# Projections spread among the maxima, routing weights of the second half read from DRAM, fewer stack transfers, and x on two queues

## The diff under test

- The projections of groups 1 and 2 and the second half of the values were after the 16th maximum; now two projections lie after the 8th and the 12th maximum, and the second half of the values and the projections of group 2 after the 16th, all ahead of the first score. The modulation's matmuls stand beside other maxima. Four matmuls whose result nobody reads ("fillers") follow the first two projections, three the last.
- In the second chunk of the first expert layer there is no routing matmul. The routing weights are transposed in float32, stored to DRAM, and read back as rows that are spread over partitions, up to three steps ahead.
- One transfer stacks the halves of key and query of a head's part together: 48 transfers rather than 96.
- ScalarE starts the transfer of the row of maxima that it has copied; SyncE did.
- The second half of x is loaded by SyncE's queue rather than ScalarE's. GpSimd's first loads wait for x, and the bulk of the modulation's weights waits for GpSimd's loads.

```diff
-VALUES_AT = 1
+AFTER = {1: [("values", 0)], 7: [("project", 1, 0)], 11: [("project", 1, 1)], 15: [("values", 1), ("project", 2, 0),
+                                                                             ("project", 2, 1)],
+         31: [("project", 3, 0), ("project", 3, 1)]}
+AHEAD = 3
+BESIDE = (2, 4, 5, 6, 8, 9, 10, 12, 13, 14)
 FIRST, RATE = 7 * HG - 2, 11
...
+        wT = wt_place[0:E0, 0:CH]
+        routing_d = nc.dram_tensor("routing_d", (E0, CH), F32).ap()
+        onehot = sb("onehot", [P, E0 * I0 // 2 + E1 * P // 2])
+        wbc = onehot[:, 0:E0 * I0 // 2].rearrange("p (a t) -> p a t", a=AHEAD)
+        onehot = onehot[0:3 * E0]
         pick0 = onehot[:, 0:E0 * I0 // 2].bitcast(BF16)
...
+        def key_and_query(g, i, k):
+
+            a16 = arena[i * QK:(i + 1) * QK, :].bitcast(F16)
+            key = O_SRCK // 2 + (2 * g + (0, 1, 0)[k]) * S
+            apart = O_CTX // 2 + (2 * g + (1, 1, 0)[k]) * S - key
+            return a16[:, key:key + 2 * apart].rearrange("p (o n) -> p o n", o=2)[:, :, 0:S]
...
         for m in range(MAXIMA):
             slots.append(("maximum", m))
-            if m == VALUES_AT:
-                slots.append(("values", 0))
-            if m == UNITS - 1:
-                slots += [("project", 1, 0), ("project", 1, 1), ("values", 1), ("project", 2, 0), ("project", 2, 1)]
-            if m == 2 * UNITS - 1:
-                slots += [("project", 3, 0), ("project", 3, 1)]
-        ROW0 = slots.index(("project", 1, 0))
-        BEFORE = slots.index(("project", 2, 0))
+            slots += AFTER.get(m, [])
+        ROW0 = slots.index(("values", 1))
+        BEFORE = slots.index(("maximum", UNITS))
...
-            sp.wait_ge(ld_x[NC - 1], 16)
+            sp.dma_start(x[:, CT:NT, :], a["x"][CH:S, :].rearrange("(n p) d -> p n d", p=P)).then_inc(ld_x[1], 16)
+            sp.wait_ge(ld_up, 3 * 16)
             sp.dma_start(wmod[:, 0, :, 2 * D:6 * D], a["wmod0"][:, :, 2 * D:6 * D]).then_inc(ld_mod[1], 16)
             sp.dma_start(wmod[:, 1], a["wmod1"]).then_inc(ld_mod[2], 16)
-
-            def load_stack(g, h):
-
-                for st, src, halves in ((kst, srck, (0, 1, 0)), (qst, srcq, (0, 0, 1))):
-                    for k in range(3):
-                        if halves[k] == h:
-                            for i in range(HG):
-                                sp.dma_start(st[k * QK:(k + 1) * QK, g, i, :],
-                                             src[i * QK:(i + 1) * QK, g, h, :]).then_inc(stack_ld[g], 16)
-
-            def load_row(h):
-
-                q, g = divmod(h, G)
-                sp.wait_ge(mT_ready, h + 1)
-                sp.dma_start(qst[96:97, g, :, q * CH:(q + 1) * CH], mT).then_inc(mrow_ld, 16)
+            for dst, src in ((bd[:, :], a["bd"]), (bd8[:, :], a["bd8"])):
+                sp.dma_start(dst, src).then_inc(ld_const, 16)
+
+            def load_stack(g, k):
+
+                for i in range(HG):
+                    sp.dma_start(stacks[k * QK:(k + 1) * QK, g, :, i, :],
+                                 key_and_query(g, i, k)).then_inc(stack_ld[g], 16)
...
                 load_stack(g, 0)
                 sp.wait_ge(lo_done, 4 * (g + 1))
                 load_stack(g, 1)
+                load_stack(g, 2)
                 if g == 0:
 
                     sp.wait_ge(row_copied, 3)
                     sp.dma_start(mod[:, :, :].rearrange("p l m -> p (l m)")[:, 4:16],
                                  mod_row).then_inc(ld_modcols, 16)
-                if g in (0, 2):
-                    load_row(g // 2)
-            for h in range(2, HALVES):
-                if h == G + 1:
-                    load_sums(0)
-                load_row(h)
-                if h == HALVES - 2:
-                    load_reciprocals(0)
-
+
+            load_sums(0)
+            load_reciprocals(0)
             load_sums(1)
             load_reciprocals(1)
             sp.wait_ge(w_split, PAIRS0 + PAIRS1)
             sp.dma_start(bkv, a["bkv1"]).then_inc(ld_bkv, 16)
+
+            sp.wait_ge(wT_ready, NC)
+            sp.dma_start(routing_d, wT).then_inc(st_routing, 16)
+            sp.wait_ge(st_routing, 16)
+            sp.wait_ge(moe[0]["wb_ready"], NF0)
+            for j in range(NF0):
+                if j >= AHEAD:
+                    sp.wait_ge(moe[0]["wgu_done"], NF0 + j - AHEAD + 1)
+                e0, e1 = j * P // I0, (j * P + P - 1) // I0
+                cut = e1 * I0 - j * P
+                for p0, p1, e in ((0, cut, e0), (cut, P, e1)):
+                    sp.dma_start(wbc[p0:p1, j % AHEAD, :],
+                                 routing_d[e:e + 1, :].to_broadcast([p1 - p0, CH])).then_inc(ld_wbc[j % AHEAD], 16)
...
-            for dst, src in ((wd[:, :, :], a["wd"]), (b81[0:LK, :], a["b81"]), (pe81, a["pe81"])):
+            v.memset(vals[:, :, :], 1.0).then_inc(pool_init, 1)
+
+            pool.wait_ge(ld_x[0], 16)
+            for dst, src in ((wd[:, :, :], a["wd"]), (b81[0:LK, :], a["b81"])):
                 pool.dma_start(dst, src).then_inc(ld_wd, 16)
+            pool.wait_ge(ld_x[1], 16)
+            pool.dma_start(pe81, a["pe81"]).then_inc(ld_wd, 16)
...
         def _(act):
-            def load_x(c):
-                act.dma_start(x[:, c * CT:(c + 1) * CT, :],
-                              a["x"][c * CH:(c + 1) * CH, :].rearrange("(n p) d -> p n d", p=P)).then_inc(ld_x[c], 16)
-
-            load_x(0)
+            act.dma_start(x[:, 0:CT, :], a["x"][0:CH, :].rearrange("(n p) d -> p n d", p=P)).then_inc(ld_x[0], 16)
             act.dma_start(ident[:, :], a["ident"]).then_inc(ld_ident, 16)
-            load_x(1)
-            for dst, src in ((bd[:, :], a["bd"]), (bd8[:, :], a["bd8"])):
-                act.dma_start(dst, src).then_inc(ld_const, 16)
...
                                      ACT.Copy).then_inc(mT_ready, 1)
+                q, g = divmod(h, G)
+                act.wait_ge(mT_ready, h + 1)
+                act.dma_start(qst[96:97, g, :, q * CH:(q + 1) * CH], mT).then_inc(mrow_ld, 16)
...
+                if n == 1:
+                    act.wait_ge(moe[0]["wb_ready"], NF0)
+                    nc.scalar.activation(wT, bank[7][0:E0, 0:CH], ACT.Copy).then_inc(wT_ready, 1)
+                    return
+                if n == 2:
+                    act.wait_ge(st_routing, 16)
                 nc.scalar.activation(w3T[0:3 * n_exp, lo:lo + nt * P],
                                      bank[7][0:3 * n_exp, 0:nt * P // 2].bitcast(BF16), ACT.Copy).then_inc(wT_ready, 1)
...
                 empty_slot(e)
-                if slots[e] == ("values", 0):
-                    for k in range(3):
+                if slots[e][0] == "maximum" and slots[e][1] in BESIDE[KT - 1::KT]:
+
+                    k = BESIDE.index(slots[e][1]) // KT
+                    if k < 3:
...
+                if slots[e] == ("project", 0, 1):
+                    keep_clock(up16[0][:, 0, :], 2, 4)
                 if e == ROW0:
 
                     pe.wait_ge(const_ready, 1)
                     pe.wait_ge(row_copied, 3)
                     pe.wait_ge(gate_raw, 2)
                     max_transposes(0)
+                if slots[e] == ("project", 2, 1):
+                    keep_clock(up16[0][:, 0, :], 3, 3)
...
                 for t in range(nt):
+                    if n == 1:
+                        ins = nc.tensor.transpose(bank[7][0:n_exp, t * P:(t + 1) * P], prob[:, t, 0:n_exp], ident[:, :])
+                        continue
...
                 def routing(c, j):
 
+                    if c:
+                        return
                     if l == 1:
-                    if c * nf + j >= 1:
-                        pe.wait_ge(s["wgu_done"], c * nf + j)
+                    if j >= 1:
+                        pe.wait_ge(s["wgu_done"], j)
                     mm(bank[5][:, 0:w], pick, w3T[0:rows, c * w:(c + 1) * w], start=True,
                        stop=True).then_inc(s["wb_ready"], 1)
...
-                step(v.tensor_tensor(pr, pr, over(1, n_exp, nt), ALU.mult))
+                ins = v.tensor_tensor(pr, pr, over(1, n_exp, nt), ALU.mult)
+                if n == 1:
+                    ins.then_inc(route_ready, 1)
+                    return
+                step(ins)
                 for k in range(3):
...
-                        dve.wait_ge(s["wb_ready"], tau + 1 - (0, NSH)[l])
+                        weight = bank[5][:, 0:w]
+                        if c:
+                            dve.wait_ge(ld_wbc[j % AHEAD], 2 * 16 * (j // AHEAD + 1))
+                            weight = wbc[:, j % AHEAD, :]
+                        else:
+                            dve.wait_ge(s["wb_ready"], tau + 1 - (0, NSH)[l])
                         dve.wait_ge(s["u_read"], tau + 1 - (0, NSH)[l])
-                        v.tensor_tensor(wgu[:, e, 0:w], bank[5][:, 0:w], gu[:, e, 0:w],
+                        v.tensor_tensor(wgu[:, e, 0:w], weight, gu[:, e, 0:w],
                                         ALU.mult).then_inc(s["wgu_done"], 1)
```

(15 more changed lines are left out.)

## What the kernel has to compute

```python
h = layernorm(x) * (1 + ca) + sa
c_kv, c_q = h @ W_DKV + b_DKV, h @ W_DQ + b_DQ                # 64 latents
k = [c_kv @ W_UK + b_UK, (h @ W_KR + b_KR) * pe]              # 16 heads of 16 + 16
q = [c_q @ W_UQ + b_UQ, (h @ W_QR + b_QR) * pe]
attn = softmax(q @ k.T / 4);  ctx = attn @ (c_kv @ W_UV + b_UV)
x = x + ga * (ctx @ W_O + b_O)
h = layernorm(x) * (1 + cb) + sb
w = top8(softmax(h @ gate_w.T)), normalised                   # 32 experts of 96
x = x + gb * sum_e w[:, e] * ((silu(h @ Wg[e]) * (h @ Wu[e])) @ Wd[e])
```

## Baseline

| | before |
|---|---|
| time, median of 3 runs | 586.22 us (580.67 to 590.69) |
| the profiled execution | 590.75 us; span of its slowest core, core 0, 588.7 us |
| spans of the eight cores in it | 573.6 to 588.7 us |
| mean granted TensorE clock of each core | 0.92 (core 0) to 0.961 (core 7) |
| busy, share of core 0's span | TensorE 93%, VectorE 63%, ScalarE 46%, GpSimd 29% |
| chain that ended last | TensorE 76%, VectorE 15%, DMA 3%, issue 3%, ScalarE 2% |

### Profiler output for the unedited kernel

How to read it: one execution, slowest core, us unless ns; L and a number is a source line. 1 busy time by engine, 2 the same in 40 slices (tenths; PEclk the granted TensorE clock), 3 DMA queues, 4 the chain that set the end, 5 groups by cost and what they waited for, 6 DMA issues and landing times.

```text
span 588.7 us, 7896 instructions; the slowest of 8 cores (573.6 to 588.7 us)
## 1 busy us (share of the span) xinstructions
PE 545.8 (93%) x2955; PEld 245.7 (42%) x2955; DVE 372.7 (63%) x604; ACT 268.1 (46%) x483; POOL 168.8 (29%) x295
## 2 busy tenths in 40 slices
PE   6779899999999999997888999998999999988796
PEld 4321311222222222252234566664566555654574
DVE  3578567488988999733354546849666446466644
ACT  2332444577777777858732214342243234222432
POOL 3400960000000026577689005998000000020000
PEclk8778555599999999998998999999999999999899
DMA  7522177040000003142313100332000000010000
GB/s 181 179 47 65 36 183 195 7 97 6 0 2 1 3 1 108 25 118 77 108 56 112 56 0 3 106 111 68 1 1 0 2 1 1 1 28 0 2 1 18
DMA packets 12613, 29.53 MB, mean 50 GB/s; under 512 B 3950, under 2 KB 5710, under 8 KB 12348
## 3 DMA queue, kind: packets, MB, share of 16 engines
q0 software_dynamic: 3584, 17.29, 9.6%
q1 hardware_dynamic: 7504, 10.57, 7.0%
q10 hardware_dynamic: 1488, 1.18, 0.8%
HBM read 22.33 MB, written 0.26 MB: 38 GB/s over the span
## 4 chain that ended last, share of the span: by engine, by line
PE 76%; DVE 15%; DMA 3%; issue 3%; ACT 2%; SPq 0%; ACTq 0%; DVEq 0%
PE psum L979 21%; PE psum L837 11%; PE psum L823 11%; PE psum L1050 10%; PE psum L751 7%; DVE mpart L1180 3%; PE psum L715 3%; PE psum L847 2%; DMA x<-in_x 2%; PE psum L933 2%; PE psum L1000 2%; PE psum L706 1%; DVE arena L1142 1%; PE psum L731 1%; PE psum L700 1%
## 5 line engine op out<-in xcount | busy, mean ns | idle before, releaser
L1180 DVE TENSOR_REDUCE mpart<-psum 128x2 f16<-128x1024 f32 x128 | 151.5, 1220 | 32.8 <-PE psum L751 32.0
L594 ACT ACTIVATE shared<-psum 128x512 f32<-128x512 f32 x256 | 138.7, 599 | 63.1 <-PE psum L823 60.4
L979 PE MATMUL psum<-arena 128*128 128x512 f16 (+1 forms) x720 | 155.0, 361 | 3.0 <-DVE shared L1410 1.6
L1410 DVE TENSOR_TENSOR shared<-psum,shared 128x512 f32<-128x512 f32 (+1 forms) x56 | 36.5, 652 | 104.1 <-PE psum L979 100.8
L640 ACT ACTIVATE shared<-psum 128x512 f32<-128x512 f32 (+1 forms) x60 | 33.3, 554 | 149.3 <-PE psum L979 148.9
L823 PE MATMUL psum<-arena 97*128 97x512 f16 x256 | 93.6, 416 | 4.4 <-ACT shared L594 3.1
L439 POOL CAST arena<-stage 128x256 f16<-128x256 f32 x114 | 43.9, 431 | 186.2 <-PE psum L837 152.2
L979 PEld LDWEIGHTS psum<-arena 128*128 128x128 f16 x720 | 70.3, 99 | 64.1 <-issue 2.8
L1050 PE MATMUL psum<-arena,shared 128*128 128x256 f16 x648 | 81.4, 274 | 0.9 <-DVE shared L1338 0.9
L443 POOL TENSOR_TENSOR arena<-stage,arena 128x256 f16<-128x256 f32 x114 | 75.7, 694 | 1.6
L837 PE MATMUL psum<-shared,arena 128*32 128x512 f32 x512 | 75.2, 662 | 0.9 <-ACT shared L594 0.7
(11 more groups left out here) (163 smaller groups left out, 418.3 us busy)
## 6 DMA issues: line engine op xcount, KB each, us to landing
stage<-in_w_moe POOLq DMA_DIRECT2D x19, 768.0 KB, 4.9
arena<-arena SPq DMA_DIRECT2D x96, 64.0 KB, 2.0
arena<-in_wmod SPq DMA_DIRECT2D x1, 1536.0 KB, 9.5
x<-in_x ACTq DMA_DIRECT2D x2, 512.0 KB, 7.9
arena<-in_wmod SPq DMA_DIRECT2D x1, 1024.0 KB, 5.5
onehot<-in_onehot POOLq DMA_DIRECT2D x1, 768.0 KB, 8.6
arena<-in_wmod SPq DMA_DIRECT2D x1, 512.0 KB, 8.9
arena<-in_wopad POOLq DMA_DIRECT2D x1, 512.0 KB, 4.8
```

The lines of the kernel that those rows point to most:

```text
L594: nc.scalar.activation(probs[:, r % 2, i, :], bank[score_slot(h, r, i) % 3], ACT.Exp, scale=DH ** -0.5).then_inc(exp_done, 1)
L979: ins = mm(bank[b][:, 0:w], W[:, j, wh, o:o + P], h[:, k, cols], start=(n == 0), stop=(n == len(terms) - 1))
L1180: v.tensor_reduce(mpart[:, h % 2, kh, t * HG + 2 * j:t * HG + 2 * j + 2], ps.rearrange("p (o s) -> p o s", o=2), AX.X, ALU.max).then_inc(m ...
L1410: v.tensor_tensor(gu[:, e, 0:w], bank[4][:, 0:w], sil[:, e, 0:w], ALU.mult).then_inc(s["u_read"], 1)
```

## Measured

Change in run time: -2.8%.

The changed kernel takes 568.6 us (median of four executions, 564.09 to 570.42), the kernel before 588.46 us (median of four, 580.67 to 599.04). The ratio of the executions that are compared is 0.972, with a 95% interval of 0.965 to 0.979. Executions in which one die (four of the eight cores) ran at a lower clock than the other, or that took over 1.5% longer than the kernel's fastest, are left out of all comparisons; where only such a one was profiled, its stages are read on the cores that kept their clock.

The account below looks back on a forecast made before the run. The prediction took TensorE to bound the slowest core, at its lower clock between 60 and 118 us, and the first expert layer's second half; 5 + 3 + 10 = 18 us off 586.2 gives 568 us, 8 times in 10 between 555 and 581.

Parts of the forecast that it names:

- Routing: Second half of first expert layer: 24 routing matmuls of 0.21 us become DMA reads, so 5 us leave TensorE's path.
- the first weights just land in time: Second half of first expert layer: the first routing weights, after a store and a load, should just land before they are needed.
- The start: Kernel start: x ends the wait, 12.0 us after its issue; with the other loads held back, an estimated 3 us less.
- The clock: 75 to 120 us: projections and fillers among the maxima hold TensorE's clock, worth 20 us on the slowest core; half counted, 10 us.
- The row sends: ScalarE's sends of the rows of maxima: claimed to be off the path, with no time counted.
- the halved transfers: Stack transfers of key and query, halved in number: claimed to be off the path, with no time counted.

## Review

### Why the prediction was right in the sum and wrong in a term

The time, the direction and the sum came out (18 us forecast; the ratio of 0.972 makes some 16 us, and the mean span of the eight cores fell by 18.2 us), but two of the three terms had wrong sizes, one too small and one too large, and that their errors cancelled is luck. The main cause of the measured outcome is three gains on the path that sets the end: the expert stage without its 24 routing matmuls got 6.6 us shorter, the way to the first latent matmul 6.4 us, and the two stretches from the first maximum to the first expert matmul 4.7 us together, 3.4 of them ahead of the first score, where TensorE's clock was higher.

**Routing, forecast 5 us: right in mechanism and near in size.** The first expert stage went from 226.0 to 219.5 us. With the routing matmuls put back alone it took 224.6 to 227.6 us again on the four cores compared, and the mean span rose by 4.6 us. The forecast that the first weights just land in time held for TensorE: on core 1 VectorE waited 2.8 us for the first two reads, TensorE for none. Beyond the 5 us of the 24 matmuls, some 1.5 us came at other waits of the stage and was not traced.

**The start, forecast 3 us: the term was too small by half, in part for a cause that the prediction did not see.** It counted only the earlier arrival of x, and that gave more than forecast: VectorE begins with the second half 4.6 us earlier. What came after x was slow too. Four VectorE instructions that normalise the second half took 3.7 to 4.9 us beside GpSimd's splits of weights (into high and low halves), where the same four took 1.38 us for the first half. The change sends GpSimd's loads later, so the splits come later, and the four take 1.4 us. With nothing but GpSimd's splits held back in the kernel before, the first latent matmul came 3.1 us earlier. The two do not simply add up, as filler matmuls stand in the way on some cores; how the 6.4 us divide was not measured. With the start put back alone in the changed kernel, the mean span rose by 6.8 us. The Trainium skill's page "SBUF — State Buffer", section "Who interferes with whom", says that VectorE and GpSimd share a pair of ports, and that a VectorE instruction in a two-port mode, which a `tensor_scalar` can enter, and a GpSimd instruction shut each other out, the one issued first holding the pair for its whole length. The 4.90 and 1.38 us of this case agree; in which mode these four instructions ran, no run shows.

**The clock, forecast 10 us: too large, and set in the wrong stretch.** The prediction took it that projections and fillers among the maxima would spare the slowest core much of the lower clock that it showed from 60 to 118 us, up to 20 us of time, and counted half. They kept the clock up ahead of the first score: between first maximum and first score the cores spent 3 us at 1.2 GHz, before 18. That stretch went from 32.5 to 29.1 us though it took in two projections and three fillers, some 4 us of matmuls; an estimate from these numbers, half of the 15 us less the 4, gives 3.5 us, and 3.4 were measured. With the old order and no fillers, everything else changed, it was 32.5 us again, with 18 us at 1.2 GHz. But on all eight cores the clock then fell 2 to 5 us after the first score (before, 6 to 9 us ahead of it), and between there and 140 us the cores still spent 22 us at 1.2 GHz (27 us before), one of them 41 us. The scores' stage got 1.3 us shorter though two projections had left it. So 4.7 us came in place of 10, most of them where the prediction had not looked for any.

**The row sends, forecast as off the path together with the halved transfers: wrong, and they took back part of the gain.** ScalarE sends the row of maxima (4 KB) some 2 us after SyncE has begun to start twelve stack transfers of 128 KB. On five of the eight cores GpSimd's load of expert weights (twice 768 KB) was moving just before, too, and TensorE's next score, which needs the row, started 3.9 to 6.0 us after the row was sent: TensorE stood still for 1.7 to 3.8 us, and all five cores fell to the lower clock, three for some 3 us and two for some 17 us. On the three cores where that load was over, no score waited for the row, nor on any core with the old order, where it was over too. In the kernel before SyncE sent that row itself, ahead of these transfers. One wait added to the changed kernel, so that the transfers of the fourth group follow the row, took the scores' stage from 216.1 to 210.5 us and the mean span from 558.4 to 553.4 and 556.2 us, and no core fell a second time. With it the two stretches from first maximum to first expert matmul take 239.8 us in the one execution profiled, 10.1 less than before the change: about what the prediction had counted for the clock, had the row not been on the path.

Put back one at a time, the start, the routing and the order raise the mean span by 6.8 + 4.6 + 6.0 = 17.4 us of the 20.4 us that lie between the changed kernel and the kernel before in the executions compared. The time itself, that of the slowest core, does not show these shares: the three kernels took 570.7, 569.3 and 569.2 us (medians of the executions compared), hardly more than 568.6. In them the slowest core lies 3.1 to 4.4 us above the mean of the eight, with the whole change 7.1 us, since there the lower clock lasts from 7 to 41 us on different cores; the slowest core pays for that spread. The transfers were not put back alone, so what halving them is worth by itself is open. Open too, as no run tests it, is why the clock falls after the first score. What the rows show is that on each of the eight cores TensorE was busy for only 2.1 to 2.2 of the first 3 us from its first score on, at a granted clock of 0.89 to 1.00; its waits there were of 0.2 to 0.5 us each, the longest for VectorE.

### What to carry to other kernels

Compare the durations of the same instruction at two places of one page before a stage is costed: four instructions at 1.38 us and the same four at 4.90 us say that another engine is in the way, and moving that engine's work is a gain that no count of instructions shows. Start a small transfer that the next matmul waits for ahead of the bulk, or make the bulk wait for it; a queue of its own did not keep the row from landing late. Look also at what else is moving then: the same transfers in the same order did no harm where a third engine's load was over. Where the slowest core is set by the clock, judge a change by the stages, averaged over the cores, and look in the trace where the clock falls: each fall is priced by itself, and work that kept the clock up in one stretch did not keep it up in the next.

### What the runs showed of the hardware that was not expected

- A fully busy TensorE stays at 1.2 GHz for long: core 1 of the changed kernel was busy for all of the 15 us from 75 us on, at a granted clock of 0.50, and came back to 1.00 only near 103 us; core 4 of the same kernel came back near 89 us.
- How late a transfer of 4 KB on ScalarE's queue lands depended on all that moved at the time. With twelve transfers of 128 KB on SyncE's queue held back behind it, it landed within 1.8 us on core 2. With these started 2.2 us ahead and nothing else moving, the score that needs it started without a wait 2.2 to 2.3 us after its issue on all eight cores of the kernel with the old order. With GpSimd's load of expert weights moving just before as well, it started after 3.9 to 6.0 us on five cores of the changed kernel. The Trainium skill's page "DMA: Bandwidth & Descriptors", section "Issuing engines are not separate DMA queues", says that transfers started by different engines run on the same 16 DMA engines and interleave; these numbers agree.
- Standing still for 3.5 us was followed by some 17 us at the lower clock on core 2 of the changed kernel: 37 matmuls in the 15 us from 90 us on, against 87 without the wait. Three other cores that stood still for 1.7 to 2.9 us at the same place spent some 3 us there.
